# A vision block on eight cores: the first two image pairs embedded chunk by chunk together, two operands left whole and ten in halves, four more warm-up products, new orders on every engine

### What does this kernel compute?

```python
patches = x -> (64, 196 tokens, 768 pixels)          # 3 channels, 16 x 16 patches
h = einsum('npd,ed->npe', patches, W) + b + positional_embedding(256)
n = layernorm(h)
s = einsum('bsd,de,bte->bst', n, qk, n) / 16         # causal mask, then softmax
h = h + einsum('bst,btd,de->bse', softmax(s), n, ov)
n = layernorm(h); prev = n moved by one token
xr, xk = mu_r * n + (1 - mu_r) * prev, mu_k * n + (1 - mu_k) * prev
h = h + sigmoid(xr @ W_r.T) * (square(relu(xk @ W_k.T)) @ W_v.T)
```

### Which lines change?

Pairs 0 and 1 are embedded together: chunk 0 of both, chunk 1 of both, and so on. Chunk 0 of either pair is whole; the other ten are in halves, which needs tiles for the halves of both pairs, so those of pair 0 lie in the tiles xr, xk and kk, which are used only much later. The transfers go in the order of chunks of both pairs, with chunk 1 of pair 0 first. Four products of zeros (`fill`) follow the seven. Every engine's list, the engines that do the small steps and the PSUM banks are chosen anew, for the rest of the kernel too; the last half product comes ahead of `project_kv(3, 0)` now. The second pair no longer waits for the first to free the tiles of the halves.

```diff
-FIRST_SPLIT = (2, 3, 4)
+FIRST_SPLIT = (1, 2, 3, 4, 5, 7, 8, 9, 10, 11)
...
+        head_split = [xr_s, xk_s, kk_s, *pat]
...
         def first_high_part(eng, n):
             eng.wait_ge(first_came[n], 16)
-            if n >= PC:
-                for m in range(DC):
-                    eng.wait_ge(*embedded[m].done(0, 0))
-            copy(eng, pat[n // 2 % PG][0][:, n % 2, :], pix[n // 2][:, n % 2, :]).then_inc(first_high.sem(0, n), 1)
+            copy(eng, head_split[n // 2][0][:, n % 2, :], pix[n // 2][:, n % 2, :]).then_inc(first_high.sem(0, n), 1)
...
-            for n in range(PC):
-                sp.dma_start(first[:, n, :], head[n]).then_inc(first_came[n], 16)
-            chunk_of_second(6); chunk_of_second(7); patches(1, 1); patches(1, 2); weight(0); patches(2, 0); patches(2, 1)
...
+            chunk_of_first(1); chunk_of_first(0); chunk_of_second(6); chunk_of_second(7); chunk_of_first(2); chunk_of_second(8)
+            chunk_of_first(3); chunk_of_second(9); chunk_of_first(4); chunk_of_first(5); weight(0); chunk_of_second(10)
+            chunk_of_second(11); patches(2, 0); patches(2, 1); patches(2, 2); weight(4); patches(3, 1); weight(1); weight(2)
...
+            def fill(k, *free):
+
+                wait(pe, *free)
+                pe.matmul(bank("W", 0, k)[:, 0:128], warm_tile[:], warm_tile[:], start=True, stop=True)
...
             def embed_first(n, m, *free):
                 wait(pe, *free)
-                pe.wait_ge(first_came[n], 16)
+                a, k = divmod(n, PC)
+                e = slice(m * 128, (m + 1) * 128)
+                pe.wait_ge(first_came[k], 16)
                 if n in FIRST_SPLIT:
-                    pe.wait_ge(*wp_low.done(0, n))
+                    pe.wait_ge(*wp_low.done(0, k))
                     pe.wait_ge(*first_low.done(0, n))
...
+                    mm = three_pass(bank("E", a, m)[:, 0:PAIR], (WpH[:, k, e], WpL[:, k, e]),
+                                    [part[:, n % 2, :] for part in head_split[n // 2]], k == 0, k == PC - 1)
+                else:
+                    pe.wait_ge(first_came[n], 16)
+                    mm = pe.matmul(bank("E", a, m)[:, 0:PAIR], Wp_w[:, k, e], pix[n // 2][:, n % 2, :],
+                                   start=k == 0, stop=k == PC - 1)
...
-            embed_first(0, 1); embed_first(0, 0); embed_first(1, 0); embed_first(1, 1); embed_first(2, 0); embed_first(2, 1)
-            embed_first(3, 0); embed_first(3, 1); embed_first(4, 0); embed_first(5, 0); embed_first(4, 1); embed_first(5, 1)
-            embed_chunk(6, 0); embed_chunk(6, 1); turn_h(0, 0); turn_h(0, 1); embed_chunk(7, 1); embed_chunk(7, 0); embed(1, 1, 1)
...
+            fill(5); fill(1); fill(4); fill(0); embed_first(0, 0); embed_first(6, 0); embed_first(0, 1); embed_first(6, 1)
+            embed_first(1, 0); embed_first(1, 1); embed_first(7, 1); embed_first(7, 0); embed_first(2, 0); embed_first(2, 1)
+            embed_first(8, 1); embed_first(8, 0); embed_first(3, 0); embed_first(3, 1); embed_first(9, 1); embed_first(9, 0)
+            embed_first(4, 1); embed_first(4, 0); embed_first(5, 0); mean_columns(0); embed_first(5, 1); embed_first(10, 1)
+            embed_first(10, 0); turn_h(0, 0); turn_h(0, 1); embed_first(11, 0); embed_first(11, 1); embed(2, 0, 0); embed(2, 0, 1)
```

More of the change, by code:

```diff
@@ L75 @@
 ENGINES = {
[L76 to L82, removed]
+    "x2_normal": "aavvaaaavvaaaavv", "first_high": "-aaaaavvvvvv", "first_low": "-vvvvvggggvg", "wp_high": "avaavv",
+    "wp_low": "vgvvvv", "pat_high": "aaaava", "pat_low": "vvvvvg", "last_gated": "vv", "embed_T": "aaaaavva",
+    "ht_done": "avaavvva", "q_done": "vavavaav", "p_normal": "avvavaaaavvaavva", "pt_done": "aavvaavvaaaaaaaa",
+    "z_high": "vaaaaaaa", "prev_r": "aaaaaaaa", "prev_k": "aaaaaaaa", "relu_done": "aaaaavaa", "kk_done":
+    "aaaaaaaa", "result_done": "vgvgvvv", "ov_high": "a", "ov_low": "g", "added": "vv", "x_line_copied": "avaa",
+    "w_high": "v-ava", "w_low": "v-vvg", "h_high": "aaavavva", "h_low": "vggvvgvv", "r_high": "vaaaavva", "r_low":
+    "ggvvgvvv", "k_high": "avaaaaaa", "k_low": "gggggvgv", "kk_high": "vavaaaav", "kk_low": "gggvvggv",
 }
@@ L202, in f32 @@
             return tile.bitcast(F32)
-        first_came = [sem(f"first_came{n}") for n in range(PC + 2)]
+        first_came = [sem(f"first_came{n}") for n in range(2 * PC)]
         w_came = [sem(f"weight_came{n}") for n in range(5)]
@@ L208, in block_kernel @@
         pix_in = [sem(f"pix_came{k}") for k in range(RING)]
-        row_x_in, row_y_in, line_x_out, line_y_out = (
-            [sem(f"{s}{k}") for k in range(2)] for s in ("row_x_came", "row_y_came", "line_x_stored", "line_y_stored"))
+        row_x_in, line_x_out = ([sem(f"{s}{k}") for k in range(2)] for s in ("row_x_came", "line_x_stored"))
         stored = [[sem(f"stored{k}_{c}") for c in range(DC)] for k in range(2)]
@@ L216, in pix_came, with came @@
         def pix_came(a, g):
[L218 to L223, removed]
+            return pix_in[ring(a, g)], 16
+        def came(sems, a):
+            return sems[a % 2], 16 * (a // 2 + 1)
         zeroed, to_exp, ident_made, mask_made, average_made, power_made, borders_zero, bias_done, rest_done = (
@@ L231, in block_kernel @@
         centred = [sem(f"centred{n}") for n in range(2)]
-        first_high, first_low = (Stage(sem, name, PC + 3) for name in ("first_high", "first_low"))
+        first_high, first_low = (Stage(sem, name, 2 * PC) for name in ("first_high", "first_low"))
         wp_high, wp_low = (Stage(sem, name, PC) for name in ("wp_high", "wp_low"))
         ov_high, ov_low = (Stage(sem, name, 1) for name in ("ov_high", "ov_low"))
-        embedded = [Stage(sem, f"embedded{m}", PG) for m in range(DC)]
+        embedded = [[Stage(sem, f"embedded{a}_{m}", PG) for m in range(DC)] for a in range(PAIRS)]
         def stages(per_pair, *names):
@@ L381, in patches_high @@
             eng.wait_ge(*pix_came(a, g))
[L382 to L385, removed]
+            for m in range(DC):
+                eng.wait_ge(*embedded[a - 1][m].done(0, g))
+            copy(eng, pat[g][0][:], pix[ring(a, g)][:]).then_inc(pat_high.sem(a - 2, g), 1)
         def patches_low(eng, a, g):
-            eng.wait_ge(*pat_high.done(a - 1, g))
-            subtract(eng, pat[g][1][:], pix[ring(a, g)][:], pat[g][0][:]).then_inc(pat_low.sem(a - 1, g), 1)
+            eng.wait_ge(*pat_high.done(a - 2, g))
+            subtract(eng, pat[g][1][:], pix[ring(a, g)][:], pat[g][0][:]).then_inc(pat_low.sem(a - 2, g), 1)
         def embedding(eng, a, m):
@@ L394, in embedding @@
                 eng.wait_ge(bias_done, 1)
-            eng.wait_ge(*embedded[m].done(a, PG - 1))
+            eng.wait_ge(*embedded[a][m].done(0, PG - 1))
             o, i = hT[a][:, m, :], bank("E", a, m)[:, 0:PAIR]
@@ L405, in ht_part, with line_of_x_copy @@
                  ).then_inc(ht_done.sem(a, j), 1)
-        def row_of_x_copy(eng, a):
-            eng.wait_ge(*x_row_turned.done(TURNED_X.index(a), 0))
+        def line_of_x_copy(eng, a):
+            eng.wait_ge(*x_line_turned.done(a, 0))
             if a >= 2:
[L410 to L417, removed]
+                eng.wait_ge(*came(line_x_out, a - 2))
+            copy(eng, line_x[a % 2][:], bank("WX", a, 0)[0:BLOCKS, 0:TT]).then_inc(x_line_copied.sem(a), 1)
         def q_part(eng, a, c):
@@ L506, in _, with chunk_of_first @@
         def _(sp):
+            def chunk_of_first(n):
+                sp.dma_start(first[:, n, :], head[n]).then_inc(first_came[n], 16)
             def chunk_of_second(n):
-                sp.dma_start(pix[n // 2][:, n % 2, :], x[0, 0, :, n % 2, :]).then_inc(first_came[n], 16)
+                sp.dma_start(pix[n // 2][:, n % 2, :], x[0, n // 2 - PG, :, n % 2, :]).then_inc(first_came[n], 16)
             def patches(a, g):
-                if PG * a + g >= RING:
-                    b, f = divmod(PG * a + g - RING, PG)
-                    if b == 0:
-                        for m in range(DC):
[L515 to L519, removed]
+                if a == 2:
+                    for m in range(DC):
+                        sp.wait_ge(*embedded[0][m].done(0, g))
+                else:
+                    split_ones = [n for n in (PC + 2 * g, PC + 2 * g + 1) if n in FIRST_SPLIT]
+                    wait(sp, *first_low.parts(0, *split_ones))
+                    if len(split_ones) < 2:
+                        for m in range(DC):
+                            sp.wait_ge(*embedded[1][m].done(0, g))
                 sp.dma_start(pix[ring(a, g)][:], x[a - 1, g]).then_inc(pix_came(a, g)[0], 16)
@@ L524, in weight @@
                     for m in range(DC):
-                        sp.wait_ge(*embedded[m].done(0, n - 2))
+                        sp.wait_ge(*embedded[0][m].done(0, n - 2))
+                        if not {PC + 2 * (n - 2), PC + 2 * (n - 2) + 1} <= set(FIRST_SPLIT):
+                            sp.wait_ge(*embedded[1][m].done(0, n - 2))
```

(119 more changed lines are left out.)

153 lines of the change are left out of this document (24 added, 129 removed), and 31 rows, old and new, of the table BANKS.

### What did one profiled run look like?

The page is one execution under the profiler, slowest core; times in us unless marked ns, Lnnn a source line. Parts: engine busy times, 40 slices in busy tenths (PEclk is TensorE's granted clock), DMA queues, the critical chain, the costliest instruction groups (busy, mean ns, idle before and its releaser), DMA issues.

```text
span 112.8 us, 2145 instructions; the slowest of 8 cores (111.0 to 112.8 us)
## 1 busy us (share of the span) xinstructions
PE 106.0 (94%) x662; PEld 102.0 (90%) x662; DVE 90.3 (80%) x273; ACT 66.3 (59%) x162; POOL 38.5 (34%) x48
## 2 busy tenths in 40 slices
PE   6946999999999999999999999999999999999970
PEld 6815889999999999999999999999999999999970
DVE  0058887779874976969797899999999999999972
ACT  5213062340831592671769738989999998967410
POOL 6300000553065730343002030047689396343000
PEclk9999599999999999999999999999999999999999
DMA  3989988992007030002000200000000000303034
GB/s 94 253 249 297 292 293 194 296 302 102 3 1 147 1 60 0 0 3 47 8 6 3 38 17 0 0 6 0 0 0 0 0 0 12 142 0 142 0 142 142
DMA packets 5578, 9.29 MB, mean 82 GB/s; under 512 B 568, under 2 KB 3904, under 8 KB 5568
## 3 DMA queue, kind: packets, MB, share of 16 engines
q1 hardware_dynamic: 5568, 9.17, 28.5%
HBM read 7.55 MB, written 1.61 MB: 81 GB/s over the span
## 4 chain that ended last, share of the span: by engine, by line
PE 86%; DMA 6%; DVE 3%; SPq 1%; issue 1%; DVEq 0%
PE bank L835 20%; PE bank L836 19%; PE bank L837 19%; PE bank L974 8%; PE bank L954 7%; DMA first<-in_first 6%; PE bank L859 6%; PE bank L995 2%; PE bank L963 2%; PE bank L891 2%; SPq L549 1%; PE bank L877 1%; DVE gate L781 1%; PE bank L956 1%; DVE gate L774 1%
## 5 line engine op out<-in xcount | busy, mean ns | idle before, releaser
L283 POOL TENSOR_TENSOR hL<-hT,hH 128x392 fp32r<-128x392 f32 x5 | 5.7, 1136 | 21.4 <-ACT hH L277 15.5
L974 PE MATMUL bank<-PT,ht 98*128 98x196 f32 (+1 forms) x64 | 9.9, 299 | 0.0
L397 ACT ACTIVATE hT<-bank,first 128x392 f32<-128x392 f32 x5 | 2.9, 588 | 11.8 <-PE bank L837 7.8
L974 PEld LDWEIGHTS bank<-PT,ht 98*128 98x128 f32 x64 | 9.7, 190 | 0.0
L954 PE MATMUL bank<-hT,q 128*98 128x98 f32 (+1 forms) x64 | 9.2, 289 | 0.0
L571 POOL TENSOR_TENSOR rstd_shift<-var_epsY,minus_half 98x4 f32<-98x4 f32 x4 | 4.1, 1030 | 14.6 <-DVE var_epsY L700 14.6
L566 POOL TENSOR_TENSOR rstd<-var_epsX,minus_half 98x4 f32<-98x4 f32 x4 | 4.1, 1013 | 14.7 <-DVE var_epsX L700 14.7
L606 ACT ACTIVATE P<-P,neg_max 98x98 f32<-98x98 f32 (+1 forms) x16 | 6.5, 411 | 4.0 <-DVE neg_max L741 4.0
L835 PE MATMUL bank<-pat1H,WpH 128*128 128x392 f32 x16 | 6.0, 373 | 2.4 <-DVE pat1L L283 2.0
L673 DVE BATCH_NORM_STATS2 statX<-bank 98x6 f32<-98x256 f32 x16 | 6.5, 422 | 2.0 <-PE bank L859 2.0
L283 POOL TENSOR_TENSOR xkL<-xk,xkH 128x392 fp32r<-128x392 f32 x6 | 6.2, 1036 | 4.5 <-DVE xkH L277 2.7
(11 more groups left out here) (174 smaller groups left out, 376.2 us busy)
## 6 DMA issues: line engine op xcount, KB each, us to landing
first<-in_first SPq DMA_DIRECT2D x6, 328.0 KB, 6.5
pix<-in_x SPq DMA_DIRECT2D x5, 392.0 KB, 7.9
out<-gate SPq DMA_DIRECT2D x7, 196.0 KB, 1.9
first<-in_x SPq DMA_DIRECT2D x3, 392.0 KB, 5.8
row_x<-stored_line_x SPq DMA_DIRECT2D x4, 150.1 KB
pix<-in_x SPq DMA_DIRECT2D x2, 196.0 KB, 8.6
qk<-in_attn_qk SPq DMA_DIRECT2D x1, 256.0 KB, 10.2
first<-in_ffn_W_k SPq DMA_DIRECT2D x1, 256.0 KB, 4.9
```

The source lines that it names most:

```text
L283: return eng.tensor_tensor(o, full, f32(high), ALU.subtract)
L974: mm = pe.matmul(bank("Z", a, m)[:, i * T + k * TT:(i + 1) * T], ht[a % HT_RING][:, 2 * i + k, e], PT[a % 2][:, i, key_block(k)], start=k ...
```

### How long did it take before?

| | |
|---|---|
| median of 3 runs (lowest, highest) | 115.73 us (115.34, 115.78) |
| time of the profiled execution | 115.01 us |
| its span, first to last instruction, slowest core (core 6) | 112.8 us |
| spans of the eight cores | 111.0 to 112.8 us |
| TensorE (PE) busy | 106.0 us, 94% |
| VectorE (DVE) busy | 90.3 us, 80% |
| ScalarE (ACT) busy | 66.3 us, 59% |
| GpSimd (POOL) busy | 38.5 us, 34% |
| chain that ended last | PE 86%, DMA 6%, DVE 3% |

### What did the forecast say?

TensorE was taken to bound the kernel from 9 us to the tail. Gains of 0.75 (head), 0.35 (products), 0.5 (clock) and 0.2 (tail) summed to 1.8 us, so 115.73 became 113.9 us, between 112.2 and 115.8.

### Faster or slower?

Slower: a run takes 10.4% more time than it did.

The changed kernel takes 127.52 us (median of 4 runs, 127.42 to 127.93), against 115.72 us for the kernel before on the same chip: a ratio of 1.1043, 95% interval 1.0996 to 1.1089. The profiled execution took 127.59 us. A ratio in this document leaves out the executions in which one die ran slower than the other as a whole, or which took over 1.5% more than the fastest of their kernel.

What follows compares the result with a forecast made beforehand.

Steps and rivals of the forecast that it cites:

- the warm-up products lie in time that is idle anyway: In the head: the added products of zeros run while TensorE would stand idle, so nothing was counted for them.
- a gain of 0.5 us: Clock: core 2, at full clock, must have waited longer for data and should gain more from the fuller head, 0.5 us.
- a lower clock as a way to the other side: Later start lowers some core's clock for longer; 2.7 us of this or new waits makes 116.6 us; slower had 0.12.
- Head: TensorE's start: 2.3 us of waiting, less 1.15 for the later start and 0.4 for remaining waits, 0.75 us won.
- New orders: After 20 us: new orders leave TensorE waiting; 2.7 us of this or lower clock makes 116.6 us; slower had 0.12.
- Products: Embedding products: two whole chunks instead of three, a whole product 0.71 us against 0.54 for three passes, 0.35 us won.
- Tail: At the end: last half product ahead of the last projection leaves VectorE one step less behind TensorE, 0.2 us won.

### Why was the prediction wrong?

It said 113.9 us, between 112.2 and 115.8, and gave 0.12 to slower by over 0.5%. Measured were 127.52 us.

**Main cause.** The changed kernel adds four products of zeros in the head and leaves TensorE less idle time there than before: 0 to 1.9 us a core from 1 to 10 us in the profiled execution, where it was 1.3 to 2.0 us. Then one to three of the four pairs of cores fall from the full clock of 2.4 GHz to 0.81 of it, a level between 2.4 and 1.2 GHz, at 11 to 12.5 us in the profiled execution, and stay there to the end. TensorE sets the end throughout, so such a core takes about 125 us where its neighbours take 113 to 115 in the same execution. 15 of 16 executions of the changed kernel, in three sets of runs, had such a pair; of the kernel before, measured beside it, 4 of 26 had one (for 4 of these 26 the clocks are not on record, but they took 115.3 to 115.8 us, so none of them had). That the products of zeros decide it is shown from both sides. With fourteen more of them in the kernel before and nothing else changed, four at its start and ten in its pause, that kernel took 129.05 us, with a low pair in 5 of 6 executions, beside 2 of 11 without them. With the four extra products of zeros left out of the changed kernel, it took 116.68 us, with a low pair in 1 of 6, beside the changed kernel's 4 of 4 and 127.10 us on the same chip.

How they do it is not shown. That they fill idle time is the nearest account, but it does not explain all: with the products of zeros kept and a pause of 2.4 to 3.5 us put in at 9 us on seven of eight cores, a low pair still came in 3 of 6 executions. In the profiled execution of the changed kernel one core of every pair still stood for 1.3 to 1.5 us before its first real product, in the two pairs that fell as in the two that did not.

**The step that failed** is "the warm-up products lie in time that is idle anyway". They were put at nothing, and through the clock they cost over 10 us. Of the real work's time they took little: on one core, in an execution at full clock, chunk 0 was there at 4.81 us and its product began at 5.91, and a wait for the next chunk followed anyway. The prediction saw the clock as a matter of standing too long, and counted a gain of 0.5 us for less of it; in that execution at full clock the means of the cores were 0.985 to 1.000, as before, so nothing was gained. It did name a lower clock as a way to the other side, but from the later start, and with 2.7 us for it and new waits together. No row of the kernel before showed a level of 0.81, but the question could have been put, since all eight of its cores had a pause of TensorE of 0.8 to 2.0 us between 7 and 10 us. The fuller head removes that pause, and the extra products shorten the one that the later start makes, from 1.0 to 2.2 us on every core without them to 0 to 1.5 us.

The Trainium skill, "TensorE: Matmul & The Clock Gate", Part 1, describes a limiter of the peak current that takes a die to 13/16 of the clock once three of its cores run dense matmuls. 13/16 is the 0.81 of these traces. By that rule the kernel before, too, should run low all the time, and it does not: 22 of 26 executions took 114.6 to 117.8 us with eight cores busy for 90 us, and where their clocks are on record the means are 0.96 to 1.00 on every core. The page has a whole die fall. Here all four cores of a die were low in 7 of the 15 low executions of the changed kernel, but in 10 of the 15 a pair was low while the other pair of its die had 0.98 to 1.00. The page has zero operands leave the limiter alone. With the pause of the kernel before filled, a core fell at 9.4 to 9.6 us in the midst of products of zeros; real ones had ended only about 1 us before, so this fall alone does not say which of the two it answers to, but the products of zeros are what took that kernel from 2 of 11 low executions to 5 of 6. On each point the measurements decide.

**Head.** The prediction had the start 1.15 us later, and 0.4 us of waits that stay. In an execution at full clock (116.82 us) the slowest core began its real products at 6.46 us in place of 4.20, 2.26 us later, because it waits for chunk 0, which is asked for second. The prediction had taken 5.35 us for a second transfer from one core; on the eight cores of the kernel before it was first used at 5.2 to 6.8 us. A wait of 0.3 us in the head stays. So the head gives 2.3 - 2.26 - 0.3, a loss of about 0.3 us in place of 0.75 us won.

**New orders.** The prediction named new waits after 20 us as the way to the other side, with 2.7 us of them. The mechanism was there and smaller, 0.6 + 1.0 = 1.6 us on that core: one wait for the fourth pair's chunks, whose transfer stands behind three weights, and one for the third pair's embedding, which VectorE comes to at 36.2 us behind statistics and splitting.

**Products.** A whole product costs 0.66 us, not 0.71, and three passes 0.54, so one chunk fewer is worth 2 x 0.12 = 0.24 us. Right in kind, and small.

**Tail.** 0.2 us were to be won by putting the last half product first. VectorE ends 109.99 to 111.28 = 1.29 us behind the last product, and before it was 108.46 to 109.75, 1.29 us as well (core 2). Nothing was won.

Together, 0.3 + 1.6 - 0.24 us makes about 1.7 us more. The last product of that core starts at 109.72 us, against 107.21 to 108.19 before on the seven cores at full clock, 1.5 to 2.5 us later. At full clock the change is thus no gain but a loss: without the extra products, over the executions without a low pair, the ratio to the kernel before was 1.011 (1.004 to 1.017), and the one execution of the changed kernel itself that kept its clock took 116.82 us, 2.9 us above the forecast. The other 10 us and more are the clock's.

### What carries over to other kernels?

Where eight cores start together and TensorE sets the end, look at the granted clock of every core, in several executions, before counting microseconds of idle time: here products of zeros in the first 10 us decided over 10 us at the end. Products of zeros in idle time are not free; try the kernel with fewer of them. When a change improves nothing at full clock either, ask first how much later the first real work begins.

### What did the runs show of the hardware that was not expected?

- A granted clock of 0.81 that comes for two neighbouring cores at once (0 and 1, 2 and 3, 4 and 5, 6 and 7), in up to three pairs in one execution, and in the changed kernel lasts to the end, 110 us on one core. Three passes of 392 columns then cost 0.60 us in place of 0.53 to 0.54.
- It comes by chance: the same program had between none and three low pairs from one execution to the next. In one execution a pair with pauses of 0.7 and 0.9 us fell and a pair with 0.2 and 0.6 us did not, so no rule on the length of the pause can be read off. In the one profiled execution of the changed kernel without a low pair every core had pauses of 0.5 to 2.1 us in all between 4 and 9 us, which fits the idle time as the cause but is one execution.
- It depends on the chip. On one chip, the kernel before had most cores at a mean of 0.97 to 0.98, and never a long fall in 19 executions. A profile there, of the same kernel with four more products of zeros, shows why: all eight cores fell to 0.81 for some 6 to 15 us between 15 and 39 us and came back by themselves. On two other chips the kernel before had the long fall in 2 of 11 executions each, and clocks of 0.96 to 1.00 otherwise.
- Without the extra products, after a pause of 1.8 us behind the first products of zeros the next products came at half the rate (1.31 in place of 0.66 us apart), while the trace's clock record stayed at 1.00. Six of the eight cores had this in that execution, two did not, with pauses of 1.0 and 1.4 us.

Open: whether the pause itself, or the slower products behind it, keeps the clock; and why with a pause of 2.4 to 3.5 us at 9 us 3 of 6 executions were low, with one of 1.0 to 2.2 us at 4.4 us 1 of 6; six executions of each do not even show that the two differ.
